# A mixture-of-experts stage: four experts as five chunks of 128 rows, with four accumulators

**Profile.** How to read it: one execution, slowest core, us unless ns; L and a number is a source line. 1 busy time by engine, 2 the same in 40 slices (tenths; PEclk the granted TensorE clock), 3 DMA queues, 4 the chain that set the end, 5 groups by cost and what they waited for, 6 DMA issues and landing times.

```text
span 694.8 us, 13478 instructions
## 1 busy us (share of the span) xinstructions
PE 592.3 (85%) x3892; PEld 493.3 (71%) x3892; DVE 395.9 (57%) x1772; ACT 301.1 (43%) x810; POOL 459.8 (66%) x434
## 2 busy tenths in 40 slices
PE   4978999999788699999988997998888888888800
PEld 3866887787677478777874665988787878878700
DVE  3886888889679778788866332333333333333310
ACT  2655666665445456666643221333333333333300
POOL 3641177777777725777777775277777777778770
PEclk9999999999989999999999999999999999999965
DMA  8997355666430034433500112499889999899636
GB/s 258 275 220 169 102 176 171 185 199 173 143 121 20 12 98 115 127 96 96 186 1 1 45 32 59 143 235 237 213 221 230 215 230 229 208 223 228 149 24 121
DMA packets 93287, 104.04 MB, mean 150 GB/s; under 512 B 15153, under 2 KB 79122, under 8 KB 93240
## 3 DMA queue, kind: packets, MB, share of 16 engines
q1 hardware_dynamic: 68136, 88.12, 43.8%
q0 software_dynamic: 25104, 15.36, 14.6%
HBM read 77.94 MB, written 44.90 MB: 177 GB/s over the span
## 4 chain that ended last, share of the span: by engine, by line
PE 38%; POOL 23%; issue 17%; DVE 10%; DMA 7%; ACT 2%; POOLq 0%; SPq 0%; DVEq 0%
PE ps L623 12%; PE ps L649 12%; POOL out L504 10%; POOL slots L487 8%; PE ps L643 6%; DMA out<-yr,tok 5%; POOL acc L504 4%; PE ps L548 2%; DVE rsn L934 1%; DVE mx L1128 1%; DVE rc L934 1%; DMA bo_all<-bo 1%; DVE X L971 1%; PE ps L741 1%; PE ps L684 1%
## 5 line engine op out<-in xcount | busy, mean ns | idle before, releaser
L487 POOL DMA_INDIRECT slots<-rows,idx x256 | 251.2, 981 | 113.5 <-issue 76.6
L504 POOL DMA_INDIRECT out<-yr,tok x64 | 89.4, 1397 | 42.0 <-issue 20.1
L741 PE MATMUL ps<-xeT,EWT 128*128 128x160 f32 x768 | 115.7, 300 | 0.4 <-ACT xeT L898 0.4
L741 PEld LDWEIGHTS ps<-xeT,EWT 128*128 128x128 f32 x768 | 106.3, 190 | 1.1 <-ACT xeT L898 0.6
L504 POOL DMA_INDIRECT acc<-yr,tok x64 | 89.3, 1395 | 26.5 <-issue 21.0
L623 PE MATMUL ps<-KT,q2T 128*128 128x512 f32 (+1 forms) x256 | 102.4, 523 | 4.1 <-ACT pe L873 4.1
L649 PE MATMUL ps<-V,pT 128*128 128x128 f32 (+1 forms) x832 | 98.2, 275 | 0.0
L649 PEld LDWEIGHTS ps<-V,pT 128*128 128x128 f32 (+1 forms) x832 | 95.4, 192 | 0.0
L758 PE MATMUL ps<-g,EWT 128*128 128x160 f32 x384 | 67.9, 313 | 22.5 <-DVE g L1238 21.8
L1252 DVE COPY tok<-er 80x2 f32<-80x2 f32 x64 | 12.1, 190 | 125.2 <-DMA acc<-yr,tok 73.1
L758 PEld LDWEIGHTS ps<-g,EWT 128*128 128x128 f32 x384 | 53.9, 189 | 28.8 <-DVE g L1238 28.4
(11 more groups left out here) (149 smaller groups left out, 963.5 us busy)
## 6 DMA issues: line engine op xcount, KB each, us to landing
EWT<-ew SPq DMA_DIRECT2D x64, 576.0 KB, 4.4
KT<-ctxT SPq DMA_DIRECT2D x16, 800.5 KB
V<-ctxN SPq DMA_DIRECT2D x16, 768.0 KB
slots<-blank SPq DMA_DIRECT2D x2, 3860.0 KB, 34.1
er<-slots SPq DMA_DIRECT2D x64, 120.6 KB, 3.3
slots<-rows,idx POOLq DMA_INDIRECT x256, 2.1
acc<-zero SPq DMA_DIRECT2D x1, 2128.0 KB
out<-pe SPq DMA_DIRECT2D x8, 256.0 KB, 2.4
```

The source lines that it names most:

```text
L487: pool.indirect_dma_start(slots, bass.IndirectOffsetOnAxis(ap=idx[:, r, k:k + 1], axis=0), rows[:, r, :], None, bounds_check=last_slot, oo ...
L504: pool.indirect_dma_start(acc, bass.IndirectOffsetOnAxis(ap=tok4[:, i, h:h + 1].bitcast(I32), axis=0), yr[:, i, h, :], None, bounds_check= ...
L741: last = mm(ps[:, bank + p, j * CAP:(j + 1) * CAP], EWT[:, i, f0 + j * P:f0 + (j + 1) * P], xeT[:, p, :], start=True, stop=True)
```

**Starting point.**

| what | value |
| --- | --- |
| median of 3 runs | 696.75 us (695.25 to 697.77) |
| the profiled execution | 696.57 us, its span 694.8 us |
| busy: TensorE matmul / VectorE / ScalarE / GpSimd | 592.3 / 395.9 / 301.1 / 459.8 us |
| indirect adds of the expert stage (L504) | 64 into `out`, 89.4 us, and 64 into `acc1`, 89.3 us |
| bytes moved by DMA | 104.04 MB, mean 150 GB/s |
| the expert stage | from about 437 us to the end of the span |

**Reference program.**

```python
shared_out = _swiglu(x, shared_w1, shared_w2)
logits = x @ wg.T                                   # 4096 tokens, 64 experts
w_topk, idx_topk = jax.lax.top_k(softmax(logits), 8)
w_topk = w_topk / w_topk.sum(-1)
# (token, choice) pairs sorted by expert; every expert takes the first CAPACITY = 160
buf = jnp.zeros((64, 160, 128)).at[se, rank].set(x[st], mode='drop')
h = jnp.einsum('ech,efh->ecf', buf, expert_w1)      # f = 2 * 384
x1, x2 = jnp.split(h, 2, axis=-1)
out = jnp.einsum('ecf,ehf->ech', x1 * silu(x2), expert_w2)
y = out[se, rank] * sw                              # weighted, 0 where dropped
combined = jnp.zeros((T, 128)).at[st].add(y)
return shared_out + combined
```

**Modification.** Experts are handled in groups of four. The 640 rows of a group are read as five chunks of 128 rows with one DMA; each chunk is transposed with 128 rows, and each expert multiplies its 160 columns out of the 640. The results go back through five transposes of 128 and are added by five indirect DMAs of 128 rows per group instead of eight of 80. The output tensor is now four accumulators one behind the other, and each of the four experts of a group adds into its own; in the last group the offsets use two of them only. A constant table tells which expert of the group owns a row of a chunk, and the gate of a row is picked by a product with it and a sum. Three accumulators of zeros are written instead of one. At the end the accumulators are loaded into SBUF in four parts each, summed on VectorE and stored: the third and fourth are loaded once fifteen groups have landed, the first and second at the end. Weights have a ring of six instead of four, and the loops over experts are written out.

```diff
+QUADS, CHUNKS, ACCS = EXPERTS // 4, 5, 4
+WRING, QRING, YRING = 6, 2, 3
+SECOND = TOKENS + SPARE
+PART = 8 * DIM
...
+    owner = (np.arange(CHUNKS)[None] * P + np.arange(P)[:, None]) // CAP
+    c[:, C_OFF:C_OFF + CHUNKS] = owner * SECOND
+    c[:, C_OFF + CHUNKS:C_OWN] = owner % 2 * SECOND
+    c[:, C_OWN:C_END] = (owner[:, :, None] == np.arange(4)).reshape(P, CHUNKS * 4)
...
-    acc1 = nc.dram_tensor("acc1", [TOKENS + SPARE, DIM], F32, kind="Internal").ap()
...
-        EWT = sb("EWT", [P, STEP, EW])
-        er = sb("er", [HALF, STEP, 2, ROW])
-        tok4 = sb("tok4", [HALF, STEP, 2])
-        gate4 = sb("gate4", [HALF, STEP, 2])
-        xeT = sb("xeT", [P, 2, CAP])
+        EWT = sb("EWT", [P, WRING, EW])
+        er = sb("er", [P, QRING, CHUNKS, ROW])
+        offs = sb("offs", [P, 2, CHUNKS], I32)
+        tok4 = sb("tok4", [P, YRING, CHUNKS], I32)
+        own4 = sb("own4", [P, CHUNKS, 4])
+        gate4 = sb("gate4", [P, YRING, CHUNKS])
+        xeT = sb("xeT", [P, 2, CHUNKS * P])
         sil4 = sb("sil4", [P, 2, FCH * CAP])
         g4 = sb("g4", [P, 2, FCH * CAP])
-        yT = sb("yT", [P, 2, CAP])
-        yr = sb("yr", [HALF, STEP, 2, DIM])
+        yT = sb("yT", [P, 2, CHUNKS * P])
+        yr = sb("yr", [P, YRING, CHUNKS, DIM])
+
+        KTf = KT[:, :, :].rearrange("p a b -> p (a b)")
+        Vf = V[:, :, :, :].rearrange("p a b c -> p (a b c)")
+        parts = [[(x3T, n) for n in range(4)], [(pe2f, 0), (pe2f, 1), (pe2f, 2), (pTf, 0)],
+                 [(pTf, 1), (pTf, 2), (KTf, 0), (KTf, 1)], [(KTf, 2), (Vf, 0), (Vf, 1), (Vf, 2)]]
+
+        def part(acc, j):
+
+            home, n = parts[acc][j]
+            return home[:, n * PART:(n + 1) * PART]
...
-            flat = acc1.rearrange("(a b) c -> a (b c)", a=32).rearrange("a (d n w) -> (a d) n w", d=4, w=532)
+            flat = out[TOKENS:ACCS * SECOND, :].rearrange("(a b) c -> a (b c)", a=P).rearrange("a (n w) -> a n w", w=404)
             for b in range(2, BATCHES):
                 load_ctx(b, b % 2, True)
                 if b == 9:
                     sp.wait_ge(s_zero, 1)
-                    sp.dma_start(flat, zero[:, :].unsqueeze(1).to_broadcast([P, 8, 532])).then_inc(s_acc, 16)
-                    sp.dma_start(out[TOKENS:TOKENS + SPARE, :], blank[0:HALF, 0, 0:DIM].unsqueeze(1)
-                                 .to_broadcast([HALF, 2, DIM])).then_inc(s_acc, 16)
-
-
-            def load_expert(e, i, after):
-                if after:
-
-                    sp.wait_ge(e_yTp, e - STEP + 1)
-                sp.dma_start(EWT[:, i, :], ew[e]).then_inc(w_in[i], 16)
-
-            def load_rows(e, i):
-                sp.dma_start(er[:, i, :, :], slots[bass.ds(e * CAP, CAP), :].rearrange("(h p) c -> p h c", h=2))\
-                    .then_inc(r_in[i], 16)
-
-            for i in range(STEP):
-                load_expert(i, i, False)
+                    sp.dma_start(flat, zero[:, :].unsqueeze(1).to_broadcast([P, 32, 404])).then_inc(s_acc, 16)
+
+
+            def load_expert(e):
+                if e >= WRING:
+
+                    sp.wait_ge(e_yTp, e - WRING + 1)
+                sp.dma_start(EWT[:, e % WRING, :], ew[e]).then_inc(w_in[e % WRING], 16)
+
+            def load_rows(q):
+                if q >= QRING:
+
+                    sp.wait_ge(e_xTp, 4 * (q - QRING + 1))
+                    sp.wait_ge(e_row, q - QRING + 1)
+                sp.dma_start(er[:, q % QRING, :, :], slots[4 * CAP * q:4 * CAP * (q + 1), :]
+                             .rearrange("(n p) c -> p n c", p=P)).then_inc(r_in[q % QRING], 16)
+
+            for e in range(WRING):
+                load_expert(e)
...
-            for i in range(STEP):
-                load_rows(i, i)
+            for q in range(QRING):
+                load_rows(q)
             for p in range(2):
                 store(chunks - 2 + p, p)
-            with sp.Fori(1, EXPERTS // STEP) as k:
-                for i in range(STEP):
-                    load_expert(k * STEP + i, i, True)
-
-                    sp.wait_ge(e_xTp, (k - 1) * STEP + i + 1)
-                    sp.wait_ge(e_row, (k - 1) * STEP + i + 1)
-                    load_rows(k * STEP + i, i)
+            for s in range(EXPERTS - WRING):
+                load_expert(s + WRING)
+                if s % 4 == 2 and s // 4 + QRING < QUADS:
+                    load_rows(s // 4 + QRING)
+
+
+            def load_part(acc, j, arrived):
+                src = out[acc * SECOND:acc * SECOND + TOKENS, :].rearrange("(p r) c -> p (r c)", p=P)
+                sp.dma_start(part(acc, j), src[:, j * PART:(j + 1) * PART]).then_inc(arrived[j], 16)
+
+            for p in range(2):
+                sp.wait_ge(d_st[p], 16 * (TOKENS // BANK // 2))
+            for c in (2, 3, 4):
+                sp.wait_ge(e_add[c], 16 * (QUADS - 1))
+            for j in range(4):
+                load_part(2, j, f_early)
+                load_part(3, j, f_early)
+            for c in range(CHUNKS):
+                sp.wait_ge(e_add[c], 16 * QUADS)
+            for j in range(4):
+                load_part(0, j, f_late)
+                load_part(1, j, f_late)
+            final = out[0:TOKENS, :].rearrange("(p r) c -> p (r c)", p=P)
+            for j in range(4):
+                sp.wait_ge(f_sum, j + 1)
+                sp.dma_start(final[:, j * PART:(j + 1) * PART], part(0, j)).then_inc(f_out, 16)
+            sp.wait_ge(f_out, 64)
...
-            def add(e, i, k):
-                if not (isinstance(e, int) and e < 2):
-
-                    pool.wait_ge(e_add[i % 2], 32 * (2 * k + i // 2))
-
-                wait_apart(pool, s_blank, e_y, e + 1)
-                for h in range(2):
-                    acc = out if i % 2 == 0 else acc1
-                    pool.indirect_dma_start(
-                        acc, bass.IndirectOffsetOnAxis(ap=tok4[:, i, h:h + 1].bitcast(I32), axis=0),
-                        yr[:, i, h, :], None, bounds_check=last_row, oob_is_err=True,
-                        compute_op=ALU.add).then_inc(e_add[i % 2], 16)
-
-
-            pool.wait_ge(s_acc, 32)
+            def add(q, c, *landed):
+
+                for chunk, n in landed:
+                    wait(pool, e_add[chunk], 16 * n)
+                pool.wait_ge(e_y, CHUNKS * q + c + 1)
+                pool.indirect_dma_start(
+                    out, bass.IndirectOffsetOnAxis(ap=tok4[:, q % YRING, c:c + 1], axis=0),
+                    yr[:, q % YRING, c, :], None, bounds_check=last_row, oob_is_err=True,
+                    compute_op=ALU.add).then_inc(e_add[c], 16)
+
+
+            pool.wait_ge(s_acc, 16)
             for p in range(2):
                 pool.wait_ge(d_st[p], 16 * (TOKENS // BANK // 2))
-            for i in range(STEP):
-                add(i, i, 0)
-            with pool.Fori(1, EXPERTS // STEP) as k:
-                for i in range(STEP):
-                    add(k * STEP + i, i, k)
-            for p in range(2):
-                pool.wait_ge(e_add[p], 32 * (EXPERTS // 2))
-
-            pool.dma_start(out[0:TOKENS, :].rearrange("(p r) c -> p (r c)", p=P),
-                           acc1[0:TOKENS, :].rearrange("(p r) c -> p (r c)", p=P),
-                           accum_op=ALU.add, max_dma_last_dim=4096).then_inc(f_add, 16)
-            pool.wait_ge(f_add, 16)
+            for q in range(QUADS - 1):
+                add(q, 0, (0, q), (1, q))
+                add(q, 1, (2, q))
+                add(q, 2, (3, q))
+                add(q, 3, (4, q))
+                add(q, 4)
+
+            q = QUADS - 1
+            add(q, 0, (0, q), (1, q))
+            add(q, 1, (2, q))
+            add(q, 2, (0, q + 1), (1, q + 1))
+            add(q, 3, (2, q + 1))
+            add(q, 4)
...
-            def step(e, i, k, lo, hi):
-                p = i % 2
-                if lo <= 0 <= hi:
-                    pe.wait_ge(e_xT, e + 1)
-                    pe.wait_ge(w_in[i], 16 * (k + 1))
-                    if not (isinstance(e, int) and e < 2):
-                        pe.wait_ge(e_g, e - 1)
-                    for f0, bank in ((FFN, 3), (0, 1)):
-                        for j in range(FCH):
-                            last = mm(ps[:, bank + p, j * CAP:(j + 1) * CAP], EWT[:, i, f0 + j * P:f0 + (j + 1) * P],
-                                      xeT[:, p, :], start=True, stop=True)
-                        last.then_inc(e_h, 1)
-                if lo <= -1 <= hi:
-                    i1 = (i + 1) % STEP
-                    pe.wait_ge(r_in[i1], 16 * (k + 1 + (i + 1) // STEP))
-                    if not (isinstance(e, int) and e < 0):
-                        pe.wait_ge(e_xT, e + 1)
-                    for h in range(2):
-                        last = tr(ps[:, 0, h * HALF:(h + 1) * HALF], er[:, i1, h, 0:DIM], ident[0:HALF, 0:HALF])
-                    last.then_inc(e_xTp, 1)
-                if lo <= 1 <= hi:
-                    pe.wait_ge(e_g, e)
-                    if not (isinstance(e, int) and e < 2):
-                        pe.wait_ge(e_yT, e - 1)
```

(204 more changed lines are left out.)

**Forecast.** GpSimd's adds bound the expert stage before; TensorE and DMA would next, at 3.2 us per expert. 27 us gained in the stage less 14 lost in the tail, 13 net, gave 684 us, range 672 to 698.

**Effect.** The kernel now needs 5.8% less time.

The kernel after takes 655.3 us (653.68 to 656.35, 4 runs) against 697.1 us before (695.25 to 697.77, 4 runs). The ratio is 0.942, with an interval of 0.937 to 0.946: 41.8 us less. The predicted time was 684 us with a range of 672 to 698, so the direction was right and the size too small by 29 us. The profiled span went from 694.8 to 654.5 us.

The account below looks back on a forecast made before the run.

Parts of the forecast that it names:

- last adds that land near 650 us: End of expert stage: 205 us at 3.2 us per expert, compute until about 642, last adds land near 650 instead of 677.
- Step 1: Expert stage: GpSimd sets the pace at 3.46 us per expert; five adds per four experts take at most 3.2.
- bounded at 2.23 us: GpSimd in the expert stage: an add of 128 rows, scaled by rows from 80, takes at most 2.23 us plus 0.3.
- Step 2: Expert stage after the change: TensorE and DMA limit next, taken as 3.2 us per expert, 205 us for the stage.
- TensorE's figure: Expert stage: 3.19 us per expert from 255 matmuls between 437 and 474 us, about 3.1 with three transposes fewer each way.
- The DMA's 3.25 us: Expert stage: DMA share of 0.94 at 3.46 us means 3.25 us of DMA work per expert.
- the prediction's strongest way to be slower: Expert stage: DMA is the true limit, stage gains only 5 us, tail costs 20: about 712 us; chance of slower 0.12.
- 8 us were allowed (642 to 650): End of expert stage: computing ends at about 642 us and the last adds land near 650.
- Step 3: Kernel's end: 8.4 MB read, 2.1 MB written at 265 GB/s, 40 us; after overlap the tail is 31 to 33 instead of 18.
- The early loads: Kernel's end: loads of the third and fourth accumulators, 16 us, start near 640 and lie half over the last group.
- Step 4: Zeroing of the accumulators: the larger zeroing lies in slices with little traffic and costs nothing.

**Why the prediction had the right cause and the wrong size.**

**The main cause.** GpSimd's time for its indirect adds set the pace of the expert stage, and the change took it below TensorE's time. Before, GpSimd spent 1.395 us on each indirect add of 80 rows and about 0.3 us up to the next, twice per expert: 3.46 us per expert between 516 and 580 us, while TensorE had gaps of 12% there. After, five adds of 128 rows at 1.541 us serve four experts, 2.3 us per expert, and TensorE runs without a gap at 2.72 us per expert. In that stretch before, GpSimd waited for no result and for no landing; all its idle time is put down to issue (us, times, longest):

```profile
POOL acc L504 <- issue: 7.4, 19, 0.7
POOL out L504 <- issue: 5.9, 18, 0.8
```

VectorE waited for landings there (37.0 us), but GpSimd never waited for VectorE, so these waits follow GpSimd's pace and do not set it. The runs bear this out. The kernel before with only half of its adds took 663.3 us, which is 32.6 of the 41.8 us, and GpSimd then waited for VectorE's results, 33 of the 64 us. Waits for landings were the smaller part of what the adds cost: 8.2 us on GpSimd in the whole stage before, and with four accumulators instead of two and all 128 adds kept, which removes them, the kernel before took 685.4 us, 10 us less. In the other direction, two fills of about 0.43 us put behind each add on GpSimd, with all else of the change in place, slowed it to 3.5 us per expert and brought the time back to 700.1 us.

**The rest.** Three transposes fewer each way per group of four experts save TensorE's own time: putting them back cost about 9 us. 32.6 and 9 make 41.6 of the 41.8 us, but that they meet so closely is partly luck, since the first is a single run and some smaller terms cancel: the first matmul of the stage comes 3.5 us later (440.35 for 436.84 us; 2.2 us of it lie ahead of the last scatter, and the first load of rows, now 482.5 KB instead of 120.6, takes 3.6 us instead of 2.3) and the tail is 1.7 us longer. Written-out loops gave 3 us in the kernel before; what the ring of six alone is worth was not tried, but the kernel before with half of its adds kept its ring of four, and TensorE was busy there for 63.4 of 64 us.

**Where the missing 29 us lie.** The forecast was 684 us, made of last adds that land near 650 us and a tail of 31 to 33 us. They landed 15 us earlier, and the tail was 13 us shorter.

**Step 1: GpSimd sets the pace before, and the change takes it out.** Right. The cost of an add of 128 rows was bounded at 2.23 us by scaling with the rows, and measured 1.541: 48 rows more cost 0.146 us, 3 ns each. On a straight line through these two sizes some 1.15 us of an add do not depend on its rows. The Trainium skill, page "Perfetto Trace Analysis", section "DMA Instruction — SWDGE (GPSIMD)", says that the time shown for such an instruction ends when the descriptors have been written and not when the data has moved. The trace agrees as to the data: the instruction shows 1.54 us, and the data lands 3.2 to 8.1 us after its start.

**Step 2: the next limit at 3.2 us per expert.** This is the first step that failed: the stage was forecast to go on at 3.2 us per expert, held by TensorE at about 3.1 us and by the DMA at 3.25 us. It measured 2.72, and 0.48 us times 64 are 31 us of compute. Both figures were read too high. The waits of TensorE in the kernel before between 437 and 474 us (us, times, longest):

```profile
PE ps L750 <- DMA er<-slots: 2.3, 5, 0.8
```

- TensorE's figure started from 3.19 us per expert with the old 22 records, from the matmuls between 437 and 474 us, counted over the whole stretch. But TensorE waited there: 2.3 us for rows whose loads came late. Its busy time in that stretch gives the better figure: 34.34 us for 255 records is 0.135 us each, and 20.5 records per expert make 2.76 us. That was to be had from the row that the prediction used.
- The DMA's 3.25 us came from multiplying the share of 0.94 with 3.46 us, as if the busy share were work. The same engines then showed a share of 1.06 at 294 GB/s instead of 226, with 2.72 us per expert. With transposes added the rate fell to 275 GB/s as TensorE slowed, so the DMA followed there too. The same holds against the prediction's strongest way to be slower, 712 us with the DMA as the true limit. The Trainium skill, page "Perfetto Trace Analysis", section "Roofline", puts the bound of one core's 16 DMA engines at about 435 GB/s; by that, the 226 GB/s before had room, and the trace agrees so far as it goes, with 363 GB/s in the busiest slice of the kernel after.

The last adds were forecast to land near 650 us and landed at 635.3. Less than the 31 us shows there. The stage started 3.5 us late, and the last group gave some back: TensorE's last transpose ends at 616.3 us and the last landing comes 19 us later, where 8 us were allowed (642 to 650). In the last group, which uses only two accumulators, the adds waited 10.3 us for landings, the longest landing being 8.12 us, while the eight early loads of the third and fourth accumulators ran beside them. That the early loads made those landings long was seen only from the order in the trace; no run took them away.

**Step 3: a tail of 31 to 33 us instead of 18.** This failed too. It measured 19.2 us instead of 17.5. Two terms were off. The early loads were taken to lie half behind the last landing, but they were done and summed by 630.2 us, 5 us ahead of it; that is 8 us. And the remaining 4.2 MB of loads and 2.1 MB of stores went at 332 GB/s between 636 and 655 us, where 265 had been taken from the first two slices of the kernel before. 6.3 MB at 332 GB/s are 19.0 us, about the 19.2 us of the tail, and 24 us at 265; that is the other 5 us.

**Step 4: the larger zeroing costs nothing.** Nearly: of 40 equal slices of the kernel after, slice 13 shows 318 GB/s and the two behind it 36 and 10, so there was room for it. The last scatter is issued at 429.9 us instead of 427.7 us. Of these 2.2 us, 1.6 are there at the first scatter already (85.7 for 84.1 us), before the zeroing is issued at 186.8 us, so some 0.6 us are left that could come from it.

**The accumulators.** The prediction had no term for waits for landings, neither before nor in the last group. Four accumulators are needed all the same: with two accumulators, and all else of the change, the kernel took 746.6 us, because a chunk holds rows of two experts and, by the order of its waits, three landings then stand in each group; a landing has a median of 3.6 us there.

**What to carry to other kernels.**

When a limit is lifted, the next one is read from busy time per piece of work at full load (here 0.135 us per matmul record, and 0.133 at full load in the kernel after), not from how fast the engine went in a stretch where it also waited. An indirect add costs GpSimd nearly the same for 80 rows as for 128, so fill all partitions even if a chunk then straddles items, and give the straddling items accumulators of their own so that no landing is waited for. A DMA share near 1 is a sign that transfers are in flight, and no proof that the DMA is full: look whether anyone waits for it.

**What the runs showed of the hardware.**

- The DMA engines went from 226 GB/s at a share of 0.94 to 294 GB/s at 1.06 with the same kinds of loads, and a load of 576 KB took 5.3 us to land instead of 4.4.
- The landing of an indirect add of 128 rows took longer where more ran beside it: median 3.6 us in the kernel with two accumulators (198 GB/s), 6.1 us in the kernel after (294 GB/s), and 8.12 us there beside eight loads of 0.5 MB.
- Reading two accumulators into SBUF behind the last landing (4.2 MB, with the two others read and summed ahead of it), summing on VectorE and storing 2.1 MB ended 19.2 us behind that landing, against 17.5 us for one accumulating DMA of 2 MB in DRAM.
